# Gate, up and down projections in seven block products instead of eight, with residual sums in 128x512 tiles on VectorE

## What was changed

Each of the three projections is split in two halves of the output features and two of the contracted features, and each 1024 tokens in two halves of 512. The four output blocks are formed from seven products of block sums (S1, S2, S3, S4 of weights; T1 to T4 of activations) instead of eight products of blocks. Gate and up run as 22 units of 14 groups of four matmuls, down as 8 units of seven groups of eleven. ScalarE copies three products of a unit out of PSUM; VectorE adds them to others, makes the sums of weights and activations, and makes the products of gate and up. The last stage works in 32 entries of 128x512: its residual sum and the product are added in place in s_rl, three buffers that are also what is stored, and are fetched again once the store has landed. The second norm and the output projection move from behind a w3 piece to its middle.

```diff
+    def fins(n):
+
+        return ("C22", "C11", "C12", "C21") if n == 0 else ("C11", "C22", "C12", "C21")
...
+        def unit(n):
+            p, th = n // 2, n & 1
+            sl = N_W3 + p
+            wt = slab[(sl + 1) % 3]
+            of = {"A11": wt[:, 0:1024], "S3": wt[:, 1024:2048], "A22": wt[:, 2048:3072], "A12": wt[:, 3072:4096],
+                  "S1": wsum["S1"], "S2": wsum["S2"], "S4": wsum["S4"]}
+
+            def product(w, bank, what, form, start=True):
+                for j in range(4):
+                    if form[0] == "T":
+                        src = XT[th][form][:, j, :] if form != "T3" else xq[:, j, 0, 2 * th + 1, :]
+                    else:
+                        src = xq[:, j, int(form[1]) - 1, 2 * th + int(form[2]) - 1, :]
+                    c0 = w * 512 + j * 128
+                    mm = t.matmul(bank, of[what][:, c0:c0 + 128], src, start=(start and j == 0), stop=(j == 3),
+                                  skip_group_check=not start)
+                mm.then_inc(t_g, 1)
+
+            Z = pZ[th]
+            if th == 0:
+                t.wait_ge(q_hs[(sl + 1) % 3], 16 * (sl // 3 + 1))
+            if n < 2:
+                t.wait_ge(v_xn2, 16 * (n + 1))
+            for w in range(2):
+                if n >= 2:
+                    t.wait_ge(v_g, vu(n - 2, "h21"))
+                product(w, Z[w], "A11", "B11")
+            t.wait_ge(v_ws, 4 * p + 1)
+            if n < 2:
+                t.wait_ge(v_xt, 4 * n + 1)
+            for w in range(2):
+                if n:
+                    t.wait_ge(v_g, vu(n - 1, "C12" + GW[w]))
+                else:
+                    t.wait_ge(*evac[N_W3 - 2])
+                product(w, pY[w], "S1", "T1")
+            t.wait_ge(v_ws, 4 * p + 2)
+            if n < 2:
+                t.wait_ge(v_xt, 4 * n + 3)
+            for w in range(2):
+                t.wait_ge(a_g, au(n, "P1" + GW[w]))
+                product(w, Z[w], "S2", "T2", start=False)
+            for w in range(2):
+                if n:
+                    t.wait_ge(v_g, vu(n - 1, "C11" + GW[w]))
+                else:
+                    t.wait_ge(*evac[N_W3 - 1])
+                product(w, pW[w], "A12", "B21")
+            t.wait_ge(v_ws, 4 * p + 3)
+            for w in range(2):
+                t.wait_ge(a_g, au(n, "U2" + GW[w]))
+                product(w, Z[w], "S3", "T3", start=False)
+            t.wait_ge(v_ws, 4 * p + 4)
+            for w in range(2):
+                t.wait_ge(a_g, au(n, "P5" + GW[w]))
+                product(w, pY[w], "S4", "B22", start=False)
+            if n < 2:
+                t.wait_ge(v_xt, 4 * n + 4)
+            for w in range(2):
+                t.wait_ge(v_g, vu(n, "C22" + GW[w]))
+                product(w, Z[w], "A22", "T4", start=False)
...
+        def down(n):
+            q, th = n // 2, n & 1
+            of = {k: wd[q & 1][:, i * 1408:(i + 1) * 1408] for i, k in enumerate(("A11", "S3", "A22", "A12"))} | dsum
+            Z, Y, W = pZd[th], pY[th], pW[th]
+
+            def product(bank, what, form, start=True):
+                for j in range(11):
+                    if form[0] == "T":
+                        src = HT[th][form][:, j, :] if form != "T3" else hq[:, j, 0, 2 * th + 1, :]
+                    else:
+                        src = hq[:, j, int(form[1]) - 1, 2 * th + int(form[2]) - 1, :]
+                    if n == 0 and j == 10 and form == "B11":
+                        t.wait_ge(v_g, vu(NFU - 1, "h21"))
+                    mm = t.matmul(bank, of[what][:, j * 128:(j + 1) * 128], src, start=(start and j == 0), stop=(j == 10),
+                                  skip_group_check=not start)
+                mm.then_inc(t_d, 1)
+
+            def p2():
+                product(W, "A12", "B21")
+
+            def p3():
+                t.wait_ge(v_ds, 4 * q + 4)
+                t.wait_ge(a_d, ad(n, "P5"))
+                product(Y, "S4", "B22", start=False)
+
+            t.wait_ge(q_wd[q & 1], 16 * (q // 2 + 1))
+            if n >= 2:
+                t.wait_ge(v_d, entry(n - 2, "C21") + 1)
+            product(Z, "A11", "B11")
+            if n == 0:
+                p2()
+            t.wait_ge(v_ds, 4 * q + 1)
+            if n < 2:
+                t.wait_ge(v_ht, 4 * th + 1)
+            product(Y, "S1", "T1")
+            t.wait_ge(v_ds, 4 * q + 2)
+            t.wait_ge(a_d, ad(n, "P1"))
+            if n < 2:
+                t.wait_ge(v_ht, 4 * th + 3)
+            product(Z, "S2", "T2", start=False)
+            p3() if n == 0 else p2()
+            t.wait_ge(v_ds, 4 * q + 3)
+            t.wait_ge(a_d, ad(n, "U2"))
+            product(Z, "S3", "T3", start=False)
+            if n:
+                p3()
+            if n < 2:
+                t.wait_ge(v_ht, 4 * th + 4)
+            t.wait_ge(v_d, entry(n, "C22") + 1)
+            product(Z, "A22", "T4", start=False)
+
...
+            for kc in range(32):
+                if f == 1 and kc == 16:
+                    (norm2 if oc & 1 else out_proj)(oc // 2)
+                if oc == 0 and kc % 8 == 0:
+                    t.wait_ge((q_R0, q_R1)[f][kc // 8], 16)
...
-            if kind == "w3" and f == 1:
-                (norm2 if oc & 1 else out_proj)(oc // 2)
+        for n in range(NFU):
+            unit(n)
+        for n in range(NG):
+            down(n)
...
+        def x_forms(th):
+            b11, g12, b21, b22 = (xq[:, :, h, 2 * th + b, :] for h in range(2) for b in range(2))
+            n0 = 4 * th
+            if th:
+                v.wait_ge(q_r1, 16 * 4)
+            v.wait_ge(v_xn2, 16 * (th + 1))
+            v.tensor_sub(XT[th]["T1"], g12, b11).then_inc(v_xt, 1)
+            v.tensor_sub(g12, b22, g12).then_inc(v_xt, 1)
+            v.wait_ge(v_xt, n0 + 1)
+            v.tensor_sub(XT[th]["T2"], b22, XT[th]["T1"]).then_inc(v_xt, 1)
+            v.wait_ge(v_xt, n0 + 3)
+            v.tensor_sub(XT[th]["T4"], b21, XT[th]["T2"]).then_inc(v_xt, 1)
+
+        def weight_sums(p, early):
+            sl = N_W3 + p
+            wt = slab[(sl + 1) % 3]
+            a11, a21, a22, a12 = (wt[:, k * 1024:(k + 1) * 1024] for k in range(4))
+            n = 2 * p - 1
+            if early:
+                v.wait_ge(q_hs[(sl + 1) % 3], 16 * (sl // 3 + 1))
+                if p:
+                    v.wait_ge(t_g, tu(n, "P6", 1))
+                v.tensor_add(wsum["S1"], a21, a22).then_inc(v_ws, 1)
+                v.wait_ge(v_ws, 4 * p + 1)
+                v.tensor_sub(wsum["S2"], wsum["S1"], a11).then_inc(v_ws, 1)
+                v.tensor_sub(a21, a11, a21).then_inc(v_ws, 1)
+            if p:
+                v.wait_ge(t_g, tu(n, "P3", 1))
+            v.wait_ge(v_ws, 4 * p + 2)
+            v.tensor_sub(wsum["S4"], a12, wsum["S2"]).then_inc(v_ws, 1)
+
+        def unit(n):
+            p, th = n // 2, n & 1
+            Z = pZ[th]
+
+            def both(what, product, piece, banks, tmp):
+                for w in range(2):
+                    v.wait_ge(t_g, tu(n, product, w))
+                    v.wait_ge(a_g, au(n, piece + GW[w]))
+                    v.tensor_add(tmp[w][:, :], banks[w], tmp[w][:, :]).then_inc(v_g, 1)
+
+            def out(what, src):
+                v.wait_ge(a_g, au(n, what))
+                c = 2 * p + int(what[1]) - 1
+                t0 = th * 1024 + (int(what[2]) - 1) * 512
+                v.tensor_mul(hatt[:, c, t0:t0 + 512], sg[("C11", "C22", "C12", "C21").index(what)], src).then_inc(v_g, 1)
+
+            both("C11", "P2", "P1", pW, s_pc[0])
+            v.wait_ge(v_g, vu(n, "C11u"))
+            if n == 2 * 8:
+                for i in range(4):
+                    v.wait_ge(q_o1[i], 16 * 4)
+            out("C11", s_pc[0][1][:, :])
+            both("C22", "P7", "P5", Z, s_pc[1])
+            v.wait_ge(v_g, vu(n, "C22u"))
+            out("C22", s_pc[1][1][:, :])
+            if n == 0:
+                x_forms(1)
+            if th and p < 10:
+                weight_sums(p + 1, True)
+            both("C12", "P3", "U2", pY, s_pc[2])
+            v.wait_ge(v_g, vu(n, "C12u"))
+            out("C12", s_pc[2][1][:, :])
+            v.wait_ge(t_g, tu(n, "P4", 1))
+            out("C21", Z[1])
+
+        def h_form(th, what):
+            b11, g12, b21, b22 = (hq[:, :, h, 2 * th + b, :] for h in range(2) for b in range(2))
+            n0 = 4 * th
+            if what == "T1":
+                v.wait_ge(v_g, vu(NFU - 1, "h21"))
+                v.wait_ge(t_g, tu(NFU - 1, "P4", 1))
+                v.tensor_sub(HT[th]["T1"], g12, b11).then_inc(v_ht, 1)
+            elif what == "T2":
+                v.wait_ge(v_ht, n0 + 1)
+                v.tensor_sub(HT[th]["T2"], b22, HT[th]["T1"]).then_inc(v_ht, 1)
+            elif what == "T3":
+                v.tensor_sub(g12, b22, g12).then_inc(v_ht, 1)
+            else:
+                v.wait_ge(v_ht, n0 + 2)
+                v.tensor_sub(HT[th]["T4"], b21, HT[th]["T2"]).then_inc(v_ht, 1)
+
+        def down_sums(q):
```

(246 more changed lines are left out.)

46 lines of the change are left out of this document (16 added, 30 removed).

## The computation

```python
def _L0_attn_ref(x, ...):
    xn = _rmsnorm(x, norm1_scale)
    ...                                   # sparse attention, gated: out * gate
    x = x + out * gate @ w_out
    xn2 = _rmsnorm(x, norm2_scale)
    x = x + jax.nn.silu(xn2 @ w_ffn_gate) * (xn2 @ w_ffn_up) @ w_ffn_down   # 1024 -> 2816 -> 1024
    return x

def _L0_ffn_ref(x, ...):
    h = silu(lin(x, w1)) * lin(x, w2)     # 1024 -> 4096
    h = gelu(lin(h, h1))                  # 4096 -> 4096
    h = gelu(lin(h, h2))                  # 4096 -> 4096
    return lin(h, w3)                     # 4096 -> 1024

xn = _layernorm(x)                        # x is (2, 8192, 1024)
x = x + _L0_attn_ref(xn, ...) + _L0_ffn_ref(xn, ...)
```

## The kernel as it stood

| | |
|---|---|
| runs | 3320.55 and 3629.12 us, median 3474.84 |
| profiled execution | 3330.37 us |
| its span, slowest core (core 5) | 3328.8 us |
| spans of the 8 cores | 3293.7 to 3328.8 us |
| granted TensorE clock, mean of core 5 | 0.982 |
| PE busy | 3190.3 us, 96% |
| DVE / ACT busy | 1887.1 us, 57% / 935.2 us, 28% |
| DMA | 490.84 MB, 147 GB/s |
| chain that ended last | PE 81%, DMA 11%, DVE 3% |

### Profiler output for the unedited kernel

The page is one execution under the profiler, slowest core; times in us unless marked ns, Lnnn a source line. Parts: engine busy times, 40 slices in busy tenths (PEclk is TensorE's granted clock), DMA queues, the critical chain, the costliest instruction groups (busy, mean ns, idle before and its releaser), DMA issues.

```text
span 3328.8 us, 45839 instructions; the slowest of 8 cores (3293.7 to 3328.8 us)
## 1 busy us (share of the span) xinstructions
PE 3190.3 (96%) x16064; PEld 1465.0 (44%) x16064; DVE 1887.1 (57%) x2390; ACT 935.2 (28%) x1656; POOL 201.3 (6%) x384
## 2 busy tenths in 40 slices
PE   5999999999997999999999999899998799999999
PEld 2444444444443444444444444344443344444444
DVE  3433288777775776758887777667773023211133
ACT  3544343333232333333333323133331001111100
POOL 0000000000000000000000000000000000000000
PEclk8999999999998999999999999899999899999999
DMA  8853366676777677676567677867667976544388
GB/s 181 220 154 109 110 119 131 119 147 139 155 152 197 142 138 149 130 161 124 120 125 145 135 164 144 217 131 151 138 133 184 220 183 157 136 76 76 68 187 232
DMA packets 236143, 490.84 MB, mean 147 GB/s; under 512 B 36096, under 2 KB 154256, under 8 KB 226576
## 3 DMA queue, kind: packets, MB, share of 16 engines
q0 software_dynamic: 54720, 234.38, 40.9%
q1 hardware_dynamic: 178544, 243.04, 24.4%
q10 hardware_dynamic: 2656, 10.49, 1.0%
HBM read 618.61 MB, written 96.23 MB: 215 GB/s over the span
## 4 chain that ended last, share of the span: by engine, by line
PE 81%; DMA 11%; DVE 3%; issue 2%; SPq 1%; ACT 1%; DVEq 0%; ACTq 0%; POOL 0%; POOLq 0%
PE p_f L670 43%; PE p_f L779 16%; PE p_f L646 10%; PE p_gm L538 7%; PE p_o L724 2%; DMA s_xl<-x_in 2%; DMA s_kvt<-d_kv 1%; DMA s_slab<-w_in 1%; DMA s_x<-x_in 1%; DMA d_gT<-s_gd 1%; DMA s_R<-d_hid 1%; SPq L1521 1%; DMA d_g<-s_gs 1%; PE p_PT L598 1%; DMA s_F<-d_frm 1%
## 5 line engine op out<-in xcount | busy, mean ns | idle before, releaser
L670 PE MATMUL p_f<-s_F,s_slab 128*128 128x512 bf16 x4784 | 1069.6, 381 | 22.6 <-DMA s_F<-d_frm 12.5
L670 PEld LDWEIGHTS p_f<-s_F,s_slab 128*128 128x128 bf16 x4784 | 461.6, 98 | 561.1 <-issue 34.6
L670 PE MATMUL p_f<-s_F,s_blk 128*128 128x512 bf16 x2384 | 537.0, 382 | 11.2 <-DMA s_F<-d_frm 7.9
L670 PEld LDWEIGHTS p_f<-s_F,s_blk 128*128 128x128 bf16 x2384 | 230.0, 98 | 282.9 <-issue 21.3
L538 PE MATMUL p_gm<-s_wm,s_xa 128*128 128x512 bf16 x1408 | 315.3, 386 | 22.3 <-ACT s_kv L1191 14.4
L779 PE MATMUL p_f<-s_xn,s_slab 128*128 128x512 bf16 x1408 | 306.5, 381 | 5.0 <-ACT s_hatt L1384 5.0
L779 PE MATMUL p_f<-s_R,s_slab 128*128 128x512 bf16 x1024 | 229.4, 386 | 27.1 <-DMA s_slab<-w_in 17.1
L646 PE MATMUL p_f<-s_blk,s_slab 128*128 128x512 bf16 x944 | 224.0, 382 | 12.7 <-DVE s_stA L1002 8.6
L538 PEld LDWEIGHTS p_gm<-s_wm,s_xa 128*128 128x128 bf16 x1408 | 139.1, 99 | 197.5 <-issue 37.9
L779 PEld LDWEIGHTS p_f<-s_xn,s_slab 128*128 128x128 bf16 x1408 | 138.2, 98 | 173.2 <-issue 8.6
L1291 ACT ACTIVATE s_stA<-s_tm,s_cst 128x512 bf16<-128x512 f32 x188 | 134.8, 721 | 260.5 <-DVE s_tm L1081 154.2
(11 more groups left out here) (144 smaller groups left out, 3019.9 us busy)
## 6 DMA issues: line engine op xcount, KB each, us to landing
s_slab<-h_in POOLq DMA_DIRECT2D x171, 512.0 KB, 6.6
s_ksp<-d_kv SPq DMA_DIRECT2D x192, 256.0 KB, 6.1
s_blk<-h_in POOLq DMA_DIRECT2D x85, 512.0 KB, 6.7
s_slab<-w_in POOLq DMA_DIRECT2D x54, 512.0 KB, 6.7
s_slab<-wf_in POOLq DMA_DIRECT2D x22, 1024.0 KB, 7.8
s_F<-d_frm SPq DMA_DIRECT2D x10, 1920.0 KB, 24.0
d_hid<-s_stA SPq DMA_DIRECT2D x32, 512.0 KB, 3.3
s_slab<-w_in POOLq DMA_DIRECT2D x16, 1024.0 KB, 15.0
```

Source lines behind the costliest of these rows:

```text
L670: mm = t.matmul(bank, wt[:, j * 128:(j + 1) * 128], s_F[i // 16][form][:, j * 512:(j + 1) * 512], start=(start and j == 0), stop=(j == 15) ...
```

## Expected

TensorE was taken to bound gate and up, TensorE and transfers together the down stage. Profiled: 3329 - 34 (gate and up) + 15 (down) = 3310 us, so 3303 us unprofiled, range 3268 to 3350.

## Timing with the edit

The kernel now needs 2.4% more time.

The changed kernel took 3404.18 us (median), the kernel before 3343.89 us, and the ratio of their times is 1.0235, 95% interval 1.0192 to 1.0277: slower, where 3303 us and slightly faster was forecast; whether by more than 2% the interval leaves just open. Both medians contain runs that another state of the chip lengthened; the ratio does not.

What follows compares the result with a forecast made beforehand.

Steps and rivals of the forecast that it cites:

- TensorE bounds gate and up: Gate and up: TensorE sets the time; 264 fewer matmuls overall remove 57 us, 38 of them here.
- a net gain of 34 us there: Gate and up: 38 us of matmuls and 8 us of waiting saved, 12 us of delays added, net -34 us.
- a wait at the stage's start: Start of gate and up: a wait of some 13 us goes and about 5 us come instead, 8 us saved.
- the sums of weights: Gate and up: in every second unit they delay ScalarE and then TensorE by about 1 us, 12 us in all.
- The first two down units take 45 us instead of 33: Start of down: eight activation sums of about 3.35 us each, three needed early, stretch two units to some 45 us.
- SyncE's wait for each store makes it 6 us: Down: 1 MB an entry takes 4.4 us at 228 GB/s; waiting for each store to land makes it 6 us.
- The sum of the down stage: Down: 45 + 21 x 6 + 6 = 177 us, against 162 before, so 15 us longer.
- The last step, from the profiled to the unprofiled time: Whole kernel: 3310 us profiled becomes 3303 us, as the earlier unprofiled run took 3320.55 us against 3330.37 profiled.
- The other side: Down: store waits run into queued loads, 9 us an entry, 72 us more, 3375 us; slower by over 2% given 0.06.
- A gain of 19 us from fewer matmuls in the down stage: Down: its share of the 57 us that 264 fewer matmuls remove, 19 us.

## Afterwards

### Why the prediction was wrong

The main cause of the slowdown is the way the last stage handles the residual sums, not the arithmetic: 32 entries of 128x512 through three buffers that are summed and stored in place, each filled again only when its store has landed, with two buffers each for the other two summands, all issued by SyncE in order. SyncE stood 170 of the stage's 267 us behind stores, and an entry took 8.3 us against 4.2 us of matmuls. With that handling put on an eight-product down projection the kernel took 3408.35 us, ratio to the kernel before 1.0253; the same kernel with the old handling (128x1024, separate output tiles) took 3318.39 us, ratio 0.9983. With the change's products and eight, five and five buffers, room for which was made by not storing the second half's activation sums, it took 3333.93 us, ratio 1.0004.

- **TensorE bounds gate and up; 38 us fewer matmuls, a net gain of 34 us there.** Right in mechanism, near in size: the stage fell from 310.7 to 278.8 us in the mean of the cores, and by the same amount with gate and up changed alone. That it came so near is in part luck. The forecast took 8 us off for a wait at the stage's start, read as 13 us before; TensorE stood idle there only 5.0 us before and 4.8 us after. It added 12 us for the sums of weights; the other waits of that kind came to 3.5 us. The two misses go opposite ways.
- **Nothing was put down for the start of gate and up.** It came 10.3 us later in the mean. 6.6 us of that are waits of TensorE for the attention residual's sums in the middle of the w3 pieces, where the output projection now stands; the rest was not traced.
- **The first two down units take 45 us instead of 33, held by the activation sums.** They took 59 us on the slowest core of the changed kernel: 8.2 us of waits for activation sums and 9.8 us for residual sums, which the forecast did not have there, with slower matmuls after them. With many buffers, where residual sums came in time, they took 49 us. A sum of 5632 elements took 3.09 us instead of 3.35.
- **Each entry moves 1 MB, 4.4 us at 228 GB/s, and SyncE's wait for each store makes it 6 us.** This is the step that failed. The wait was named, and its size was wrong: an entry took 8.3 us. The 228 GB/s had been measured with six 512 KB loads and two stores allowed in flight, and was carried over to a kernel that owns seven 256 KB tiles. With so little in flight the queues were busy 0.60 of the time and moved 139 GB/s. Of SyncE's 267 us in the stage 170 were waits for stores. The stage took 259.8 us in the mean of the cores, 268.6 on the slowest, not 177.
- **The sum of the down stage counts 21 entries of 6 us after the first two units.** 24 remain there, the forecast's own worst case counts 24, and no reason is given for leaving three out. With 24 the same terms give 195 us for the stage and some 3320 us for the kernel, no gain at all. The last step, from the profiled to the unprofiled time, gives 3300 to 3302 us and not 3303; that is small.
- **The other side was put at 9 us an entry and 3375 us.** That was the outcome in kind. The kernel took 29 us more still, with the later start and the longer first units in it. Its chance of 0.06 was far too low. The page of the kernel before has a landing time for 256 KB on SyncE's queue, in the attention part:

```profile
s_ksp<-d_kv SPq DMA_DIRECT2D x192, 256.0 KB, 6.1
```

  One such landing alone fills the 6 us put down for an entry, and the store's landing, the issues and often a load's landing follow one another.
- **A gain of 19 us from fewer matmuls in the down stage.** It did not appear. With the small tiles and three buffers the down stage took 256.1 us with eight products and 259.8 us with seven. With the old tiles no run tries it; before, TensorE was busy 134.7 of 140 us and the queues 0.94 of them, so I estimate from these two that the queues would have held the stage after some 8 us of gain. With enough buffers and seven products the stage still took 192.4 us against 158.7. Three things stand in these 34 us, and how they share them was not separated: the activation sums come first (49 us for two units instead of 33), the smaller pieces run at some 12% less rate per busy time, and SyncE's issues took 124 of 140 us.

Shortening only the wait for the store is not enough. Fetching two entries ahead cut SyncE's waits for stores from 170 to 11 us and the time only to 3394.21 us, as the loads then landed late; one more buffer, still three ahead, gave 3361.44 us. With eight buffers for the residual and five each for the other two, 3333.93 us. So the time follows how many bytes may be in flight while each piece takes 5 us and more to land; what tile size, buffer count and summing in place each do by themselves was not separated further. The Trainium skill, page "DMA: Bandwidth & Descriptors", section "Anatomy of one DMA — SWDGE (gpsimd) path", says that a semaphore wait happens on the sequencer that issues, before dispatch, and, for transfers issued by GpSimd, that the fixed part is mostly the wait for the write's receipt. The trace agrees with the first: while SyncE waited for a landing at line 2048 it issued nothing, 29 times. Of the second, told of GpSimd's transfers where these are SyncE's, this trace shows only the sum, 5.4 us from issue to landing for a 256 KB store.

The granted clock of 0.76 in the stage, between the two levels of 1.2 and 2.4 GHz, is a consequence of the idle stretches, not the cause of the loss. After 1.01 us of idleness eleven matmuls took 2.53 us, at the full clock; after 8.74 us eleven took 4.85 us, near twice as long. With many buffers the clock was 0.90 with the same matmuls. The Trainium skill, page "TensorE: Matmul & The Clock Gate", section "What's actually happening", calls the throttled state the default that activity releases; the trace agrees, since the lowest clocks of the page, 0.7 to 0.8, stand where TensorE stood idle for up to 19.1 us at a time.

### What to carry to other kernels

When a change cuts tiles in half or sums in place to make room, count the bytes it leaves in flight and multiply the landing time by the number of landings in sequence; a rate measured with deep buffers does not carry over. In a queue that works in order, a fetch into a buffer just stored from blocks everything behind it. Fetching for the entry before instead removed that wait here and won next to nothing, as the loads then came late; more tiles did help. Where two limits stand at over 0.9 side by side, expect little from taking work off one of them, and ask what the room for it is taken from. And count the steps of a sum twice: three entries left out of the forecast were worth 18 us at its own 6 us each.

### What was not expected of the hardware

The landing time followed how busy the queues were more than the size: a 256 KB store took 5.4 us in the changed kernel at a DMA share of 0.60 and 13.5 us with many buffers at 0.90, about as long as 512 KB before (14.1 us). SyncE's own time for one issue grew likewise, 0.38 us in the changed kernel and 1.27 us with many buffers. Smaller pieces moved less at a nearly full queue: 201 GB/s at a share of 0.90, against 238 at 0.94. The same 33.56 MB of SyncE's transfers took 18432 packets with 128x512 tiles and 11264 with 128x1024. And a single buffer of 256 KB more was worth 43 us of 3404.
